# Self-attention: the position bias moved from a VectorE add into bf16 products on TensorE, and the shift by the maximum from GpSimd into ScalarE's exponential

## The chip, the cores and the metric

The kernel runs on one core of one Trainium2 chip. The metric is the device time of one execution in microseconds (us); less is better. The core has TensorE (matmuls, weight loads), VectorE (elementwise work and reductions), ScalarE (activations), GpSimd (elementwise work, no access to PSUM here) and SyncE (starts DMAs). Each engine works through its own queue in order, and semaphores tie the queues together.

## The reference, cut to what matters

A decoder of two layers over 32 sequences of 128 tokens, 128 features, 16 heads of 8. The first layer is causal self-attention with a position bias, cross-attention over 77 context tokens and a mixture of 8 experts; the second is linear attention, sampled (deformable) cross-attention and a spiking feed-forward part. After each a residual and a layer norm. The part that changes:

```python
att = jnp.einsum('bqhd,bkhd->bhqk', q, k) * scale
att = att / temperature
rel = pos[None, :] - pos[:, None]
bias = slopes[:, None, None] * rel[None, :, :]
bias = jnp.where(causal[None, :, :], bias, -jnp.inf)
att = att + bias[None, :, :, :]
w = jax.nn.softmax(att, axis=-1)
y = jnp.einsum('bhqk,bkhd->bqhd', w, v)
```

## The kernel before, in words

The 32 sequences form 8 groups of B = 4. A group goes through the first layer ("x" steps, functions `first`) and then, in the next round, through the second ("y" steps, functions `second`). `run` interleaves the two by the list `ORDER`, which `schedule` writes out by hand: after each x step stand the y steps of the group before. So round 0 has x steps alone, rounds 1 to 7 have both, and a last round y steps alone. Every engine walks through the same list, in that order.

Self-attention is the 22 steps `("a1", i)`, function `attention` with s = 1 on each engine. A step handles a chunk of 4 heads of one sequence (HC = 4, 16 chunks a group) as a pipeline over i:

- GpSimd (L852) masks the keys of chunk i + 2 by head into one of four `KM` buffers, so that one product gives four heads.
- TensorE computes the scores of chunk i, `[128 queries, 4 x 128 keys]`, into PSUM bank i % 2; then the transposes of the probabilities of chunk i - 4 (L492, bank 2), then the products with the values of chunk i - 5 (bank 3). At i = 11, 15, 19 and 21 the output product of a sequence comes first.
- VectorE takes chunk k = i - 1: it adds the bias out of PSUM into `Pq` (L981), which frees the bank, and takes the maximum over each head's keys (L984).
- GpSimd subtracts that maximum from `Pq` (L879).
- ScalarE takes the exponential of chunk i - 2 in place (L701), copies the transposes of chunk i - 4 out of PSUM (L690), and every fourth step the value products (L717). VectorE then divides by the sums (L995, L996) for the output product.

Between these stand the y steps: normalization of the layer before, linear attention (`kv4`, `elu`, `kvsum`, `nd`, `ratio`, `y4`; steps 2 to 7), its layer norm (steps 8 and 10), the query and offsets of the sampled attention (`q5`, `off`; steps 12, 13) and the places to sample (`scale5`, `place`; VectorE only, steps 14, 15, 16 and 18), whose result TensorE transposes in step 20. f32 products show as two matmul instructions each in the trace.

The cross-attention (steps `a2`, s = 2) uses the same functions with 77 keys and no bias, and keeps its way of working. Its steps run beside the sampled attention's heads.

Of the kernel before, what the change touches and what calls it, by code (L numbers as in the profile page):

```python
# [8 lines left out]
BF16 = mybir.dt.bfloat16  # L9
I32 = mybir.dt.int32  # L10
ALU = mybir.AluOpType
ACT = mybir.ActivationFunctionType
AX = mybir.AxisListType.X

P = 128
D = 128
H = 16
# [157 lines left out]
def decoder(nc, a, out):  # L175
    NB = a["x"].shape[0]
    G = NB // B
    with ExitStack() as ctx:  # L178
        def sb(name, shape, dt=F32):
            return ctx.enter_context(nc.sbuf_tensor(name, shape, dt))  # L180
# [4 lines left out]
        def signal(name, per, start=0):  # L185
            return Signal(sem(name), per, start)
# [80 lines left out]
        w5_off = sb("w5_off", [D, P])  # L267
        bias1 = sb("bias1", [P, H, P])
        pick = sb("pick", [NKP, HHS, NKP], F16)
# [96 lines left out]
        max_ready = signal("row_maxima_ready", NCHUNK)  # L366
        shifted = signal("scores_shifted", NCHUNK)
        probs = signal("probabilities_ready", 2 * NCHUNK)
        o_ready = signal("attention_output_ready", 2 * B)
# [23 lines left out]
        NZ = 12  # L393
        NPREP = 7
        chain = {"x": signal("vector_chain", CHAIN[0]), "y": signal("vector_chain2", CHAIN[1])}
# [4 lines left out]
        def _(sp):  # L400
# [25 lines left out]
            def first(g, step):  # L426
                if step == "load":
                    src_x, src_c = group(a["x"], g, P), group(a["ctx_1024"], g, NKEY)
                    sp.wait_ge(inputs_used.sem, inputs_used.at(g, 0))
                    sp.dma_start(xin[:, :, :], src_x).then_inc(x_loaded.sem, 16)  # L430
                    sp.dma_start(ctxin[:, :, :], src_c).then_inc(c_loaded.sem, 16)
                elif step == "prep1" and g is START:
                    sp.dma_start(bias1[:, :, :], a["c_bias1"]).then_inc(bias_loaded, 16)
                    load_late()
# [11 lines left out]
        def _(pe):  # L446
# [25 lines left out]
            def attention(g, s, i):  # L472
# [8 lines left out]
                if i < NCHUNK:  # L481
                    b = i // NCH
                    pe.wait_ge(km_ready.sem, km_ready.at(g, (s - 1) * NCHUNK + i + 1))
                    pe.wait_ge(em(("S", s, i)), bank_free(g, ("S", s, i)))
                    mm(ap(("S", s, i))[:, 0:HC * nk], qT[:, b * P:(b + 1) * P], KM[:, i % 4, :, 0:nk])\
                        .then_inc(wr(("S", s, i)), 1)
                if 4 <= i < NCHUNK + 4:
                    k = i - 4
                    pe.wait_ge(probs.sem, probs.at(g, (s - 1) * NCHUNK + k + 1))
                    pe.wait_ge(em(("PT", s, k)), bank_free(g, ("PT", s, k)))  # L490
                    for n in range(HC):
                        m = pe.transpose(ap(("PT", s, k))[0:nk, n * P:(n + 1) * P], Pq[:, k % 4, n, 0:nk],  # L492
                                         ident[:, :])
                    m.then_inc(wr(("PT", s, k)), 1)
# [14 lines left out]
            def first(g, step):  # L509
                if step == ("a1", 0) and g is START:  # L510
                    pe.wait_ge(zeroed, NZ)
                if step == "kv2" and g is START:
                    pe.wait_ge(w2_loaded, 16 * NLOAD[1])
# [173 lines left out]
        def _(act):  # L687
# [4 lines left out]
            def attention(g, s, i):  # L692
                nk = (P, NKEY)[s - 1]
                if 2 <= i < NCHUNK + 2:

                    k = i - 2
                    if s == 1:
                        act.wait_ge(shifted.sem, shifted.at(g, k + 1))
                    else:
                        act.wait_ge(em(("S", s, k)), product_read(g, ("S", s, k)))  # L700
                    act.activation(Pq[:, k % 4, :, 0:nk], Pq[:, k % 4, :, 0:nk], ACT.Exp).then_inc(probs.sem, 1)  # L701
# [95 lines left out]
        def _(pool):  # L797
# [58 lines left out]
            def first(g, step):  # L856
# [15 lines left out]
                elif step[0] in ("a1", "a2"):  # L872
                    s, i = 1 if step[0] == "a1" else 2, step[1]
                    if i + 2 < NCHUNK:
                        mask_keys(g, s, i + 2)
                    if s == 1 and 1 <= i < NCHUNK + 1:
                        k = i - 1
                        pool.wait_ge(max_ready.sem, max_ready.at(g, k + 1))
                        pool.tensor_tensor(Pq[:, k % 4, :, :], Pq[:, k % 4, :, :],  # L879
                                           mx[:, k % 4, :].unsqueeze(2).broadcast_to([P, HC, P]), ALU.subtract)\  # L880
                            .then_inc(shifted.sem, 1)
                    if i in (9, 13):
                        b = (i - 1) // 4
                        pool.wait_ge(wr(("PV", s, b - 2)), product_done(g, ("PV", s, b - 2)))
                        values(g, s, b)
                    if i == LAST:
                        inverse_deviation(g, var_ready, rs_ready, s)
                elif step == "end":
                    inverse_deviation(g, var_ready, rs_ready, 3)
# [23 lines left out]
        def _(dve):  # L913
# [10 lines left out]
            prep(dve.tensor_scalar(qscale1[:, :], qscale1[:, :], float(E) ** -0.5, None, ALU.mult))  # L924
            prep(dve.tensor_tensor(qbias1[:, :], b1_qk[:, 0:1], qscale1[:, :], ALU.mult))
            prep(dve.tensor_scalar(b5_q[:, :], b5_q[:, :], 0.5 * float(E) ** -0.5, None, ALU.mult))

# [42 lines left out]
            def attention(g, s, i):  # L970
                nk = (P, NKEY)[s - 1]
                if 1 <= i < NCHUNK + 1:
                    k = i - 1
                    c = k % NCH
                    name = ("S", s, k)
                    dve.wait_ge(wr(name), product_done(g, name))
                    if k >= 4:
                        dve.wait_ge(wr(("PT", s, k - 4)), product_done(g, ("PT", s, k - 4)))
                    src = ap(name)[:, 0:HC * nk].rearrange("p (h k) -> p h k", h=HC)
                    if s == 1:  # L980
                        dve.tensor_tensor(Pq[:, k % 4, :, :], src, bias1[:, c * HC:(c + 1) * HC, :], ALU.add)\  # L981
                           .then_inc(em(name), 1)
                        dve.wait_ge(em(name), product_read(g, name))
                        dve.tensor_reduce(mx[:, k % 4, :], Pq[:, k % 4, :, :], AX, ALU.max)\  # L984
                           .then_inc(max_ready.sem, 1)
                    else:
# [78 lines left out]
            def first(g, step):  # L1065
                half_now[0] = "x"
                if step == "prep1" and g is START:
                    dve.wait_ge(bias_loaded, 16)
                if step == "prep2" and g is START:
# [236 lines left out]


def constants():

# [3 lines left out]
    rel = q[None, :] - q[:, None]  # L1313
    bias = np.where(rel[:, None, :] <= 0, slopes[None, :, None] * rel[:, None, :], np.float32(-1e30))
    key = np.arange(NKP) - 1 - NCTR
    pick = np.zeros((NKP, HHS, NKP), np.float16)
    for j in range(HHS):
# [5 lines left out]
        "ident": np.eye(P, dtype=np.float32),  # L1323
        "bias1": bias.astype(np.float32),
        "ramp": np.tile(np.arange(-NS // 2, NS - NS // 2 - 1, dtype=np.float32), (P, H)),
# [58 lines left out]
```

## Time and profile before

| what | before |
|---|---|
| median of 3 runs | 2053.29 us (2050.6 to 2055.49) |
| the profiled execution | 2053.6 us |
| its span, first to last instruction | 2051.8 us |
| TensorE busy | 1768.9 us (86%) |
| VectorE busy | 1387.1 us (68%) |
| ScalarE busy | 1007.3 us (49%) |
| GpSimd busy | 632.3 us (31%) |

In the rows PE is TensorE, PEld its weight loads, DVE VectorE, ACT ScalarE, POOL GpSimd. Matmuls overlap, so the busy time of PE is an upper bound on its work; what a matmul costs in a full stream is better read from the starts of neighbours than from its duration. A timeline row gives the start and the length in us, the engine, the line, the operation, out<-in, the shape, how many instructions were merged, and in brackets the idle time before it with what ended that.

### The profile page before, as it was taken

The page shows a single profiled execution, that of the slowest core. Times are in us where ns is not written, and L with a number is a line of the kernel's source. Part 1 is how long each engine was busy: PE and PEld are TensorE (multiplying, and loading weights), DVE is VectorE, ACT ScalarE, POOL GpSimd, SP SyncE. Part 2 cuts the span into 40 slices and gives each one's busy share as a digit, 9 for nine tenths or more (in the row PEclk, how much of TensorE's full clock was granted, in tenths as well). Part 3 has the DMA queues.
Part 4 walks back from the last instruction along what each step waited for, and adds up shares of the span by engine and source line. Part 5 has one row for each costly group of instructions (what it writes and reads, how often), then busy time and mean ns, then how long its engine had stood idle before and what let it go on. Part 6 is the DMA issues. An engine that isn't in the chain of part 4 may idle for free. (4 is left out here: it accounts for less than half of the span.)

```text
span 2051.8 us, 40248 instructions
## 1 busy us (share of the span) xinstructions
PE 1768.9 (86%) x16160; PEld 1315.6 (64%) x16160; DVE 1387.1 (68%) x3215; ACT 1007.3 (49%) x1911; POOL 632.3 (31%) x915
## 2 busy tenths in 40 slices
PE   7889799997989879898899979999798987998583
PEld 4656667665767657666676657766576766766352
DVE  4534867677766877668675786767776687765465
ACT  4433466345663466434664346634566246643261
POOL 7303442054310733126320344205431073210020
PEclk9999999999999999999899999999999999999555
DMA  6000000000000000000000000000000000000000
GB/s 206 1 1 1 1 2 2 1 14 1 2 2 11 4 2 2 1 14 1 2 2 1 14 1 2 2 1 14 1 2 2 14 1 2 2 1 6 1 2 6
DMA packets 14623, 17.71 MB, mean 9 GB/s; under 512 B 1000, under 2 KB 11656, under 8 KB 14056
## 3 DMA queue, kind: packets, MB, share of 16 engines
q1 hardware_dynamic: 14440, 15.14, 2.4%
q8 instruction: 131, 2.15, 0.4%
q14 instruction: 52, 0.43, 0.1%
HBM read 13.04 MB, written 2.10 MB: 7 GB/s over the span
## 5 line engine op out<-in xcount | busy, mean ns | idle before, releaser
L780 ACT ACTIVATE hit<-ps,keys 96x512 bf16<-96x512 f32 x536 | 343.6, 680 | 110.9 <-PE ps L448 101.3
L448 PEld LDWEIGHTS ps<-tab,hit 96*128 96x128 bf16 x7680 | 297.6, 101 | 91.6 <-issue 31.4
L448 PE MATMUL ps<-uT,pick 96*96 96x512 f16 x640 | 287.0, 451 | 33.8 <-ACT hit L780 25.3
L905 POOL TENSOR_TENSOR scratch<-scratch 128x160 f32<-128x160 f32 x256 | 142.9, 560 | 496.7 <-DVE scratch L1189 496.7
L448 PE MATMUL ps<-tab,hit 96*128 96x32 bf16 x7680 | 295.6, 180 | 0.0
L448 PE MATMUL ps<-pt,VM 96*128 96x128 f32 (+1 forms) x2048 | 281.9, 284 | 10.2 <-issue 10.2
L448 PEld LDWEIGHTS ps<-pt,VM 96*128 96x128 f32 (+1 forms) x2048 | 259.6, 199 | 16.5 <-issue 14.4
L752 ACT ACTIVATE hT<-ps 128x512 f32<-128x512 f32 x256 | 151.2, 597 | 233.2 <-PE ps L448 233.1
L448 PE MATMUL ps<-xT,w_fc 128*128 128x512 f32 x512 | 245.9, 619 | 21.3 <-ACT hT L752 21.3
L448 PE MATMUL ps<-KM,qT 128*128 128x308 f32 (+1 forms) x512 | 230.8, 541 | 36.9 <-POOL KM L852 11.5
L842 POOL TENSOR_TENSOR vare<-mv,power 128x4 f32<-128x4 f32 x48 | 9.6, 201 | 773.2 <-DVE mv L959 773.2
L448 PEld LDWEIGHTS ps<-w_proj,hT 128*128 128x128 f32 x2048 | 235.9, 192 | 16.3 <-issue 16.2
L1189 DVE TENSOR_TENSOR scratch<-ps,w 128x320 f32<-128x320 f32 x256 | 124.4, 488 | 171.8 <-PE ps L448 171.2
L448 PE MATMUL ps<-w_proj,hT 128*128 128x128 f32 x2048 | 237.8, 275 | 0.0
L852 POOL TENSOR_TENSOR KM<-kT,early 128x512 f32<-128x512 f32 (+1 forms) x256 | 222.7, 880 | 15.0 <-PE ps L448 9.6
L701 ACT ACTIVATE Pq<-Pq 128x512 f32<-128x512 f32 (+1 forms) x256 | 139.4, 545 | 175.2 <-POOL Pq L879 159.2
L492 PEld LDWEIGHTS ps<-early,Pq 128*77 128x77 f32 (+1 forms) x1024 | 126.1, 148 | 140.0 <-ACT Pq L701 72.1
L492 PE MATMUL ps<-early,Pq 128*77 128x128 f32 (+1 forms) x1024 | 162.8, 283 | 55.5 <-ACT pt L690 41.1
L690 ACT COPY pt<-ps 128x512 f32<-128x512 f32 (+1 forms) x256 | 148.3, 579 | 123.5 <-PE ps L492 120.6
L448 PEld LDWEIGHTS ps<-xT,w_fc 128*128 128x128 f32 x512 | 88.3, 197 | 140.1 <-ACT hT L752 97.6
L879 POOL TENSOR_TENSOR Pq<-Pq,mx 128x512 f32<-128x512 f32 x128 | 139.0, 1086 | 116.8 <-DVE mx L984 116.6
L448 PEld LDWEIGHTS ps<-KM,qT 128*128 128x128 f32 x512 | 82.0, 196 | 71.4 <-issue 33.2
(162 smaller groups left out, 2378.6 us busy)
## 6 DMA issues: line engine op xcount, KB each, us to landing
xin<-in_x_dram SPq DMA_DIRECT2D x8, 256.0 KB, 3.4
w_fc<-in_L_ffn_fc_w_dram SPq DMA_DIRECT2D x1, 2048.0 KB, 21.7
out_dram<-xs SPq DMA_DIRECT2D x16, 128.0 KB, 1.8
late<-in_late_dram SPq DMA_DIRECT2D x1, 1453.0 KB, 11.4
ctxin<-in_ctx_dram SPq DMA_DIRECT2D x8, 154.0 KB
hT<-in_mask_BxS_if_dram SPq DMA_DIRECT2D x1, 1232.0 KB, 13.3
bias<-in_c_bias_dram SPq DMA_DIRECT2D x1, 1024.0 KB, 8.4
pick<-in_c_pick_dram SPq DMA_DIRECT2D x1, 720.0 KB, 17.1
```

What stands on the lines that cost most here:

```text
L448: return pe.matmul(o, lhsT, rhs, start=start, stop=stop)
L492: m = pe.transpose(ap(("PT", s, k))[0:nk, n * P:(n + 1) * P], Pq[:, k % 4, n, 0:nk], ident[:, :])
L690: act.copy(dst, ap(name) if src is None else src).then_inc(em(name), 1)
L701: act.activation(Pq[:, k % 4, :, 0:nk], Pq[:, k % 4, :, 0:nk], ACT.Exp).then_inc(probs.sem, 1)
L752: act.activation(hT[:, e % 2, c, :], ap(name), ACT.Gelu).then_inc(em(name), 1)
L780: act.activation(hit[:, j % NHIT, :], ap(("hit", j))[0:NKP, :], ACT.Relu, bias=hitbias[:, :]).then_inc(em(("hit", j)), 1)
L842: pool.tensor_tensor(vare[:, :], mv[:, :, 1], power[:, 1, :], ALU.add).then_inc(done.sem, 1)
L852: pool.tensor_tensor(KM[:, i % 4, :, 0:nk], spread_rows(kT[:, b * nk:(b + 1) * nk], HC), headmask[:, c * HC:(c + 1) * HC].unsqueeze(2).bro ...
L879: pool.tensor_tensor(Pq[:, k % 4, :, :], Pq[:, k % 4, :, :], mx[:, k % 4, :].unsqueeze(2).broadcast_to([P, HC, P]), ALU.subtract)\
L905: pool.tensor_tensor(kvs[:, h % HH, 2 * p:2 * p + 2, :, :].rearrange("q b n e -> q (b n) e"), gwt[:, k % 4, :, :, 0, :].rearrange("q b n e ...
L1189: dve.tensor_tensor(gwt[:, k % 4, :, :, :, :].rearrange("q t n s e -> q t (n s) e"), src, bc(w, 2 * E), ALU.mult).then_inc(em(name), 1)
```

## The change

The bias array changes its form: 16 heads of f32 (128 x 16 x 128) become 32 blocks of bf16 (128 x 32 x 128, the same bytes). The f32 slopes times distances are split into three bf16 parts whose sum is exact: a high part for all heads, and a middle and a low part for the even heads alone, as the others need none. TensorE adds them in PSUM ahead of the scores as products with a bf16 identity: one of 512 columns, two of 256 into the even heads' columns. VectorE's add and its wait go, and its maximum reads PSUM and comes out negated. GpSimd's subtraction goes. ScalarE takes the exponential out of PSUM into `Pq`, head by head, with the negated maximum as the bias operand, one step earlier than before (chunk i - 1 at step i); the last of the four frees the score bank. ScalarE takes over VectorE's wait for the transposes of four chunks back. TensorE waits once for the bias load, as VectorE did, and for the identity's cast.

```diff
@@ SyncE
-                    sp.dma_start(bias1[:, :, :], a["c_bias1"]).then_inc(bias_loaded, 16)
+                    sp.dma_start(bias1[:, :, :].bitcast(U16), a["c_bias1"]).then_inc(bias_loaded, 16)
@@ TensorE, attention
-                    mm(ap(("S", s, i))[:, 0:HC * nk], qT[:, b * P:(b + 1) * P], KM[:, i % 4, :, 0:nk])\
+                    scores = ap(("S", s, i))[:, 0:HC * nk]
+                    if s == 1:
+                        c = i % NCH
+                        rough = scores.rearrange("p (h t k) -> p h t k", h=HC // 2, t=2)[:, :, 0, :]
+                        mm(scores, ident16[:, :], bias1[:, c * HC:(c + 1) * HC, :], stop=False)
+                        for part in (2, 3):
+                            at = (part * NCH + c) * (HC // 2)
+                            mm(rough, ident16[:, :], bias1[:, at:at + HC // 2, :], start=False, stop=False)
+                    mm(scores, qT[:, b * P:(b + 1) * P], KM[:, i % 4, :, 0:nk], start=(s == 2))\
                         .then_inc(wr(("S", s, i)), 1)
                 if 4 <= i < NCHUNK + 4:
                     k = i - 4
-                    pe.wait_ge(probs.sem, probs.at(g, (s - 1) * NCHUNK + k + 1))
+                    if s == 1:
+                        pe.wait_ge(em(("S", s, k)), product_read(g, ("S", s, k)))
+                    else:
+                        pe.wait_ge(probs.sem, probs.at(g, k + 1))
@@ TensorE, first
                 if step == ("a1", 0) and g is START:
                     pe.wait_ge(zeroed, NZ)
+                    pe.wait_ge(bias_loaded, 16)
+                    pe.wait_ge(prepared, 5)
@@ ScalarE, attention
-                if 2 <= i < NCHUNK + 2:
+                if s == 1 and 1 <= i < NCHUNK + 1:
+
+                    k = i - 1
+                    name = ("S", s, k)
+                    if k >= 4:
+                        act.wait_ge(wr(("PT", s, k - 4)), product_done(g, ("PT", s, k - 4)))
+                    act.wait_ge(max_ready.sem, max_ready.at(g, k + 1))
+                    for n in range(HC):
+                        m = act.activation(Pq[:, k % 4, n, :], ap(name)[:, n * P:(n + 1) * P], ACT.Exp,
+                                           bias=mx[:, k % 4, n:n + 1])
+                    m.then_inc(em(name), 1)
+                if s == 2 and 2 <= i < NCHUNK + 2:
 
                     k = i - 2
-                    if s == 1:
-                        act.wait_ge(shifted.sem, shifted.at(g, k + 1))
-                    else:
-                        act.wait_ge(em(("S", s, k)), product_read(g, ("S", s, k)))
+                    act.wait_ge(em(("S", s, k)), product_read(g, ("S", s, k)))
...
@@ GpSimd, first
-                    if s == 1 and 1 <= i < NCHUNK + 1:
-                        k = i - 1
-                        pool.wait_ge(max_ready.sem, max_ready.at(g, k + 1))
-                        pool.tensor_tensor(Pq[:, k % 4, :, :], Pq[:, k % 4, :, :],
-                                           mx[:, k % 4, :].unsqueeze(2).broadcast_to([P, HC, P]), ALU.subtract)\
-                            .then_inc(shifted.sem, 1)
@@ VectorE
+            prep(dve.tensor_copy(ident16[:, :], ident))
...
-                    if k >= 4:
+                    if s == 2 and k >= 4:
                         dve.wait_ge(wr(("PT", s, k - 4)), product_done(g, ("PT", s, k - 4)))
                     src = ap(name)[:, 0:HC * nk].rearrange("p (h k) -> p h k", h=HC)
                     if s == 1:
-                        dve.tensor_tensor(Pq[:, k % 4, :, :], src, bias1[:, c * HC:(c + 1) * HC, :], ALU.add)\
-                           .then_inc(em(name), 1)
-                        dve.wait_ge(em(name), product_read(g, name))
-                        dve.tensor_reduce(mx[:, k % 4, :], Pq[:, k % 4, :, :], AX, ALU.max)\
-                           .then_inc(max_ready.sem, 1)
+                        dve.tensor_reduce(mx[:, k % 4, :], src, AX, ALU.max, negate=True).then_inc(max_ready.sem, 1)
...
-                if step == "prep1" and g is START:
-                    dve.wait_ge(bias_loaded, 16)
@@ constants, on the host
-        "bias1": bias.astype(np.float32),
+        "bias1": np.concatenate([high, middle[:, 0::2], low[:, 0::2]], 1),
```

## Rows read from the trace of the kernel before

**Rows 1.** Busy time of each engine by stage: us, busy (instructions), granted clock, DMA.

```profile
28.00:50.50 22.50, 21.97 (x142) 16.65 (x141) 16.10 (x25) 13.73 (x29) 20.60 (x24) 1.00 0.29 77
...
1647.20:1689.70 42.50, 37.58 (x211) 26.88 (x212) 36.62 (x62) 20.84 (x44) 35.02 (x41) 1.00 0.00 1
1689.70:1713.00 23.30, 15.16 (x100) 12.63 (x99) 20.59 (x46) 9.06 (x22) 3.44 (x4) 0.93 0.00 1
```

**Rows 2.** Groups by form: VectorE in 1645.9 to 1713.9, then the whole run's subtraction.

```profile
L984 DVE TENSOR_REDUCE mx<-Pq 128x4 f32<-128x512 f32 x16 | 11.0, 686 | 0.6
L981 DVE TENSOR_TENSOR Pq<-ps,bias 128x512 f32<-128x512 f32 x16 | 10.9, 681 | 1.1 <-PE ps L448 1.0
...
L879 POOL TENSOR_TENSOR Pq<-Pq,mx 128x512 f32<-128x512 f32 x128 | 139.0, 1086 | 116.8 <-DVE mx L984 116.6
```

**Rows 3.** Timeline of the stage alone, TensorE, then VectorE's first bias add.

```profile
17.90 1.96 PE L448 MATMUL ps<-KM,qT 128*128 128x512 f32 x4 [0.65 <-ACT cT L690]
...
29.18 1.02 PE L448 MATMUL ps<-KM,qT 128*128 128x512 f32 x2
...
31.37 1.02 PE L448 MATMUL ps<-KM,qT 128*128 128x512 f32 x2
32.23 0.60 PE L492 MATMUL ps<-early,Pq 128*128 128x128 f32 x4
32.67 1.06 PE L448 MATMUL ps<-pt,VM 128*128 128x128 f32 x8
...
50.57 1.02 PE L448 MATMUL ps<-KM,qT 128*128 128x512 f32 x2
...
19.14 0.69 DVE L981 TENSOR_TENSOR Pq<-ps,bias 128x512 f32<-128x512 f32 x1 [11.43 <-PE ps L448]
```

**Rows 4.** Timeline of the last shared stage: ScalarE, VectorE, TensorE.

```profile
1655.53 0.66 ACT L767 ACTIVATE scratch<-ps 128x512 f32<-128x512 f32 x1
...
1662.49 0.42 DVE L1257 TENSOR_SCALAR scratch<-ps 128x256 f32<-128x256 f32 x1 [0.79 <-PE ps L448]
...
1665.08 0.68 DVE L981 TENSOR_TENSOR Pq<-ps,bias 128x512 f32<-128x512 f32 x1
...
1688.69 1.06 PE L448 MATMUL ps<-w_off,qT 128*128 128x128 f32 x8
...
1706.57 0.54 PE L448 MATMUL ps<-early,oT 128*128 128x128 f32 x2 [0.57 <-DVE oT L996]
```

**Rows 5.** Timeline of the same stage's end: VectorE's sampling places.

```profile
1691.22 0.49 DVE L1139 TENSOR_TENSOR scratch<-ps,rows 128x320 f32<-128x320 f32 x1
...
1694.91 1.73 DVE L1126 TENSOR_TENSOR scratch<-scratch 128x320 f32<-128x320 f32 x2
...
1697.20 0.49 DVE L1126 TENSOR_TENSOR scratch<-scratch 128x320 f32<-128x320 f32 x1
...
1700.83 2.40 DVE L1126 TENSOR_TENSOR scratch<-scratch,glen 128x320 f32<-128x320 f32 x3
```

**Rows 6.** Timeline of the same stage's end: GpSimd.

```profile
1687.26 1.04 POOL L852 TENSOR_TENSOR KM<-kT,early 128x512 f32<-128x512 f32 x1
...
1695.08 1.22 POOL L879 TENSOR_TENSOR Pq<-Pq,mx 128x512 f32<-128x512 f32 x1 [4.20 <-DVE mx L984]
1700.80 1.04 POOL L879 TENSOR_TENSOR Pq<-Pq,mx 128x512 f32<-128x512 f32 x1 [4.50 <-DVE mx L984]
```

**Rows 7.** Nearest rows for new operations: 16-bit products (timeline); ScalarE groups by form.

```profile
1714.28 0.60 PE L448 MATMUL ps<-uT,pick 96*96 96x512 f16 x2
1715.70 0.42 PE L448 MATMUL ps<-uT,pick 96*96 96x512 f16 x1 [0.82 <-ACT hit L780]
...
L717 ACT COPY pv<-ps 64x128 f32<-64x128 f32 x16 | 4.1, 259 | 1.4 <-PE ps L448 1.3
...
L690 ACT COPY xT<-ps 128x512 f32<-128x512 f32 x2 | 1.2, 585 | 4.2 <-PE ps L453 4.2
...
L770 ACT ACTIVATE qT<-ps,late 128x512 f32<-128x512 f32 x1 | 0.7, 688 | 0.0
```

More of the change, by code:

```diff
@@ L10 @@
 I32 = mybir.dt.int32
+U16 = mybir.dt.uint16
 ALU = mybir.AluOpType
@@ L267, in decoder @@
         w5_off = sb("w5_off", [D, P])
-        bias1 = sb("bias1", [P, H, P])
+        bias1 = sb("bias1", [P, 2 * H, P], BF16)
+        ident16 = sb("ident16", [P, P], BF16)
         pick = sb("pick", [NKP, HHS, NKP], F16)
@@ L366, in decoder @@
         max_ready = signal("row_maxima_ready", NCHUNK)
-        shifted = signal("scores_shifted", NCHUNK)
-        probs = signal("probabilities_ready", 2 * NCHUNK)
+        probs = signal("probabilities_ready", NCHUNK)
         o_ready = signal("attention_output_ready", 2 * B)
@@ L393, in decoder @@
         NZ = 12
-        NPREP = 7
+        NPREP = 8
         chain = {"x": signal("vector_chain", CHAIN[0]), "y": signal("vector_chain2", CHAIN[1])}
@@ L973, in attention @@
                     k = i - 1
-                    c = k % NCH
                     name = ("S", s, k)
                     dve.wait_ge(wr(name), product_done(g, name))
-                    if k >= 4:
+                    if s == 2 and k >= 4:
                         dve.wait_ge(wr(("PT", s, k - 4)), product_done(g, ("PT", s, k - 4)))
@@ L1305, in _, with upper_half @@
             run(dve, first, second)
+def upper_half(t):
+    bits = t.view(np.uint32)
+    half = ((bits + 0x7FFF + ((bits >> 16) & 1)) >> 16).astype(np.uint16)
+    back = (half.astype(np.uint32) << 16).view(np.float32)
+    masked = t < -1e29
+    return half, np.where(masked, np.float32(0), t - back).astype(np.float32)
 def constants():
@@ L1314, in constants @@
     bias = np.where(rel[:, None, :] <= 0, slopes[None, :, None] * rel[:, None, :], np.float32(-1e30))
+    bias = bias.astype(np.float32)
+    high, rest = upper_half(bias)
+    middle, rest = upper_half(rest)
+    low, rest = upper_half(rest)
+    assert not rest.any() and not middle[:, 1::2].any() and not low[:, 1::2].any()
     key = np.arange(NKP) - 1 - NCTR
```

## The prediction

> **What bounds the kernel now.** I read the busy table by stage first, then the groups of the stage that changes, then the timelines of each engine in it. The changed stage runs eight times: once alone (group 0, nothing beside it) and seven times beside the second layer of the group before. Alone, between 28 and 50 us, TensorE is busy 21.97 of 22.50 us at full clock [rows 1]: it is the bound there, and a step takes 2.19 us (29.18 to 31.37), of which the scores take 0.86, the transposes 0.44 and the value products 0.89 [rows 3]. Beside the second layer the first 42.5 us have TensorE busy 37.6 and VectorE 36.6, so neither has much room; in the last 23.3 us VectorE is busy 20.6 and TensorE only 15.2 [rows 1]. There VectorE's string of sampling-place arithmetic leads to the end: TensorE's last steps wait for it. The seven shared stages follow one list, so I work out the last and multiply by 7. Times below are from the span's start.
>
> **Prices.** *VectorE* loses the bias add: 0.68 us, 0.72 to the next start, since the maximum waited for it; the maximum keeps 0.69 [rows 2]. It now reads PSUM; the add also read 512 PSUM columns in 0.68, so I take 0.69 (0.60 to the next instruction). *GpSimd* loses 128 subtractions of 1.09 [rows 2], on average 1.04 of them on its queue per step. *ScalarE*: one exponential of 512 columns becomes four of 128 columns with a bias operand. Four PSUM copies of 128 columns are 0.26 each, and a bias operand makes 0.69 of 0.59 at 512 columns, 0.10 more [rows 7]. Four without overlap: 4 x 0.36 = 1.44; without the price of the bias 1.04. I take 1.26, near the middle, and keep 1.04 and 1.44 as ends; at 1.44 the sum below would lose about 3 us. The Trainium skill ("ScalarE: Activation LUTs", What ACT_TABLE_LOAD costs) has 280 ns + 0.833 ns a column with a pointer bias and 93 ns of overlap back to back; an estimate from that page is 1.27 for the four, and the sum by it is the one below.
>
> *TensorE* gains three bf16 products a step: 512 + 256 + 256 = 1024 columns. The f32 scores are two instructions of 0.43 for 512 columns each [rows 3]. Two 16-bit products of 512 columns start 0.18 apart (0.60 for both, 0.42 for one alone [rows 7]), which makes 0.36 the lower end; at the f32 pace it would be 0.86, the upper end. I take 0.45: half the f32 pace for the two-byte operand is 0.43, and 0.02 for changing weights. The score slot becomes 1.31. The 384 identity loads lie under the products ahead of them.
>
> *Waits.* A score bank (there are two) is now free after maximum and exponential, not after the add. Behind that wait TensorE holds the transposes and value products of the same step; behind ScalarE's wait for the maximum lie the copy of the transposes and, every fourth step, that of the value products. The loop is: scores readable 0.38 after their slot (17.90 to 19.14 at a slot of 0.86 [rows 3]), maximum 0.69, exponential 1.26, 0.12 taken for the way back to TensorE: 1.31 + 0.38 + 0.69 + 1.26 + 0.12 = 3.8 us for two steps. That is under 2 x 2.64, so it bites only where second-layer work on VectorE or ScalarE stands between. ScalarE's new wait for the transposes four steps back costs nothing, since they end a step earlier. TensorE's new wait for the bias load: VectorE used that array at 19.14 before [rows 3], 1.24 after the first scores began; the same bytes on the same queue place cost 0 to 1.24 once, taken as 0. The one identity cast and the fewer signals: nothing.
>
> **The stage alone.** Before, GpSimd's two passes paced the first steps and scores 6 began at 29.18 [rows 3]. After, the loop paces them: scores 2 wait for exponential 0 (about 21.4), scores 4 for exponential 2 (24.8), scores 6 start at 29.1. No gain there. From scores 6 to 15 nine steps of 1.31 + 0.44 + 0.89 = 2.64 and two output products of 0.3 are 24.4, so scores 15 start at 53.45 against 50.57 [rows 3]: +2.9. The tail is ScalarE and TensorE in turn; the exponential moves one step earlier and takes 0.4 back. **+2.5 us.**
>
> **The stage beside the second layer.** The start is as before up to ScalarE's last linear-attention activation, which ended at 1656.19 (1655.53 + 0.66 [rows 4]) and ends 0.2 later now (its products wait for the first exponential). The next exponential starts at 1656.3. From there the chain is: exponential 2 (1.26 + 0.12), scores 4, transposes 0.44, key sums (1024 f32 columns, 1.72), scores 5, 1.33 of transposes and value products, first half of the normalizer products to VectorE (1.15), ratio 2.59 (1662.49 to 1665.08 [rows 4]), maximum 5 0.6, exponential 5 1.4, scores 7, then TensorE without a real gap: steps 7 to 13 with their y products, 1.31 + 1.33 each, plus 0.9 (output of linear attention), 0.3, 0.44, 1.75 (sampling query both ways), and 0.9 for the offsets. Step by step the offsets end at 1692.4. Before they ended at 1689.6 (1688.69 + 0.9 [rows 4]): **2.8 us later on TensorE.** Nine score slots on this chain carry the 0.45; GpSimd's wait ahead of the second normalization, and VectorE's passes, are what it gets back.
>
> But before, VectorE read the offsets only at 1691.22 [rows 5], being the later of the two. After it reads them at 1692.65: +1.43. From there to the third output product (1691.22 to 1706.57 [rows 4, 5]) VectorE works without a gap, and two things go. Two bias adds: 2 x 0.72 = 1.44. And two collisions: the two-input SBUF operations of 320 columns take 0.49 (0.525 to the next), but a pair of them took 1.73 in place of 1.02 and a triple 2.40 in place of 1.54 [rows 5], each just when GpSimd ran a subtraction (1695.08 for 1.22, 1700.80 for 1.04), while its last key masking started at 1687.26 [rows 6]. Without subtractions nothing of GpSimd lies there: 0.71 + 0.86 = 1.57. So 1.43 - 1.44 - 1.57 = -1.6 us at the third output product. ScalarE's copy of the value products that VectorE needs is done 1 us sooner, so VectorE still leads; what follows (copy, last transposes, last value products, division) has its old length. **-1.6 us, seven times -11.2.**
>
> **Sum.** 2.5 - 11.2 = -8.7. The profiled execution took 2053.6 (span 2051.8 and 1.8 around it), 0.3 over the median: 2045. Some 58 us of work go onto TensorE and 87 plus 139 leave two other engines, and yet the answer is small, as it rests on which engine is late where.
>
> **Rivals.** *No change.* VectorE's strings stay long: the collisions come from the remaining maskings instead. Then the 1.57 is not won: 0 x 7 + 2.5, 2056. For it: maskings remain and start when scores end, later than now. Against it: the last masking is issued three steps ahead of the string.
>
> *Slower: the bias products fill TensorE.* Place: the score slot; price 0.86 in place of 0.45, so 0.41 over 9 x 7 + 16 = 79 slots that lie on the chain: +32, 2077. It decides from 8.7 / 79 = 0.11 us over my slot price, which is close. For it: TensorE is full in the stage alone and nearly so in the first part of the shared one [rows 1]. Against: the 16-bit rows. One mechanism for it: the two 256-column products write two runs of 128 columns with a gap between, and no row of the kernel before has a product with a gap in its output. The Trainium skill ("PSUM — Partial Sum Buffer", Specifications) states that any non-contiguous access pattern slows matmuls significantly; by that rule it would be this rival.
>
> *Faster still.* With products of 0.36 (0.09 x 79 = 7) and exponentials of 1.04 (about 0.5 x 7 = 3.5) the time is 2034; the chain over TensorE leaves no more. For it speaks the 16-bit pair [rows 7], against it that these three products change the weights and the number format.
>
> **From these to the numbers.** A measurement of this kernel tells about 0.2%, 4.1 us, from no change. My forecast 0.55 with a gain that holds (2034 to 2049); no change 0.20; slower 0.25 (the slot price, or a chain over ScalarE longer than mine). The range runs from 2033 to 2062, which takes in both ends of ScalarE's price, the lower one of TensorE's, a slot price up to 0.66, and the rival without the collisions.
>
> **What would show it.** Right: in the stage alone a step of about 2.64 with TensorE full; the group of scores by some 0.45 longer a step; four exponentials in about 1.26; the offsets some 3 us later after the stage's start, yet the third output product sooner by 1.6; the place arithmetic at an even 0.49; shared stages about 1.6 us shorter than 66. Wrong: score slots over 1.42, TensorE waiting for exponentials at most steps (in place of three or four in the shared stage), place operations still over 0.6 on average, or a change outside this stage.

## The result, and the profile after

The changed kernel takes **2061.78 us** (median of 20 runs, 2051.55 to 2069.18) against 2053.73 (20 runs, 2050.27 to 2060.01) for the kernel before on the same chips. The ratio is 1.0034 with a 95% interval of 1.0021 to 1.0047: slower by 0.34%, where I had forecast 2045, faster by 0.4%. Its profiled execution took 2061.75, span 2059.9 with a mean granted clock of 0.924; the one before had a span of 2051.8 and 0.928.

The page of the changed kernel: busy time by engine, the granted clock in 40 slices, and the groups of the two operations that do the work now.

```profile
PE 1816.0 (88%) x16544; PEld 1346.8 (65%) x16544; DVE 1280.8 (62%) x3088; ACT 1073.6 (52%) x2295; POOL 501.5 (24%) x787
...
PEclk9999999998999999999899999999899999999655
...
L716 ACT ACTIVATE Pq<-ps,mx 128x128 f32<-128x128 f32 x512 | 146.7, 375 | 82.1 <-DVE mx L997 70.9
...
L997 DVE TENSOR_REDUCE mx<-ps 128x4 f32<-128x512 f32 x128 | 87.1, 685 | 86.6 <-PE ps L449 86.1
```

The work moved as the diff says: VectorE's add and GpSimd's subtraction [rows 2] are gone, the maximum costs 685 ns out of PSUM where it cost 686 out of SBUF, and TensorE and ScalarE hold more.

Where did the 8 us come from? I cut both traces at landmarks that a round has once: ScalarE's activation of the keys (start of self-attention) and VectorE's last residual add of self-attention and of cross-attention. Stage lengths in us, from differences of those start times; the first round is the one alone:

| | round 0 | 1 | 2 | 3 | 4 | 5 | 6 | 7 |
|---|---|---|---|---|---|---|---|---|
| self-attention, before | 51.63 | 68.62 | 68.68 | 68.67 | 69.98 | 68.61 | 68.64 | 68.66 |
| self-attention, after | 53.61 | 66.71 | 68.06 | 68.25 | 68.06 | 68.25 | 67.88 | 68.24 |
| cross-attention, before | 49.45 | 88.85 | 89.37 | 89.36 | 91.63 | 89.35 | 89.37 | 89.37 |
| cross-attention, after | 50.87 | 88.24 | **93.80** | 89.38 | **93.80** | 89.40 | **93.79** | 89.39 |

Self-attention sums to 533.49 before and 529.06 after: 4.4 won (2.0 lost in the round alone, 6.4 won in the seven shared ones). Cross-attention (with the second layer's sampled attention beside it), in which the change touches no instruction, sums to 676.75 and 688.67: 11.9 lost. The rest differs by some 0.5, and -4.4 + 11.9 + 0.5 is the 8 between the spans. So the change wins a little in its own stage and loses more in the one behind it, nearly all of it in rounds 2, 4 and 6. Two neighbouring rounds in the trace of after, 2 and 3, busy time by stretch (us, busy (instructions) of PE, weight loads, VectorE, ScalarE, GpSimd; granted clock): first the whole stage, slow and fast, then the start of each.

```profile
498.54:592.34 93.80, 85.47 (x1164) 65.30 (x1163) 61.50 (x134) 62.66 (x120) 30.89 (x54) 0.91 0.01 2
744.89:834.27 89.38, 81.32 (x1164) 64.47 (x1163) 61.50 (x134) 61.85 (x120) 30.90 (x54) 0.98 0.01 2
...
498.50:503.00 4.50, 3.16 (x17) 1.63 (x16) 2.65 (x14) 3.48 (x7) 1.22 (x2) 1.00 0.00 0
503.00:520.10 17.10, 15.74 (x159) 9.20 (x160) 4.53 (x9) 8.84 (x14) 7.55 (x14) 0.50 0.00 1
...
744.90:749.40 4.50, 3.16 (x16) 1.65 (x15) 2.65 (x14) 3.53 (x7) 1.22 (x2) 1.00 0.00 0
749.40:764.50 15.10, 13.74 (x234) 9.78 (x234) 7.02 (x14) 10.99 (x20) 8.95 (x17) 1.00 0.01 2
```

The stage has the same 1164 matmuls and the same 61.50 us of VectorE in both. What differs is 17.1 us at a granted clock of 0.50 (1.2 GHz), from 503.0. In 17.1 us TensorE gets 159 matmuls done there; in the fast round it does 234 in 15.1. Its timelines on both sides of the fall, slow round, then fast round (start, us, count, and idle time before with its releaser):

```profile
501.15 0.42 PE L449 MATMUL ps<-uT,pick 96*96 96x512 f16 x1 [0.82 <-ACT hit L802]
...
502.34 0.42 PE L449 MATMUL ps<-uT,pick 96*96 96x512 f16 x1 [0.20 <-ACT hit L802]
502.92 0.57 PE L449 MATMUL ps<-uT,pick 96*96 96x512 f16 x1 [0.16 <-ACT hit L802]
503.28 0.53 PE L449 MATMUL ps<-tab,hit 96*128 96x32 bf16 x12
503.65 0.64 PE L449 MATMUL ps<-uT,pick 96*96 96x512 f16 x1
...
504.45 0.64 PE L449 MATMUL ps<-uT,pick 96*96 96x512 f16 x1
...
747.50 0.42 PE L449 MATMUL ps<-uT,pick 96*96 96x512 f16 x1 [0.82 <-ACT hit L802]
...
748.69 0.42 PE L449 MATMUL ps<-uT,pick 96*96 96x512 f16 x1 [0.20 <-ACT hit L802]
749.27 0.42 PE L449 MATMUL ps<-uT,pick 96*96 96x512 f16 x1 [0.16 <-ACT hit L802]
749.52 0.46 PE L449 MATMUL ps<-tab,hit 96*128 96x32 bf16 x12
749.88 0.42 PE L449 MATMUL ps<-uT,pick 96*96 96x512 f16 x1
...
750.46 0.42 PE L449 MATMUL ps<-uT,pick 96*96 96x512 f16 x1
```

Both rounds run the same instructions with the same waits. Head 0 of the sampled attention is thin: each selection product waits for an activation of ScalarE, 0.82, then 0.16 to 0.20 each. One round keeps its clock through it, the other does not. The 20 runs of after fit this: the one of 2051.55 had a mean granted clock of 0.929, the one of 2069.18 had 0.917.

### The profile page after: what moved, and what is told of

Its sections match the earlier page's. It is cut to its first block and busy times, and to the rows that moved or that the text cites. A ratio compares the mean times of both kernels' runs of the same rounds, so it can differ in the third digit from the quotient of the medians.

```text
span 2059.9 us, 41160 instructions
## 1 busy us (share of the span) xinstructions
PE 1816.0 (88%) x16544; PEld 1346.8 (65%) x16544; DVE 1280.8 (62%) x3088; ACT 1073.6 (52%) x2295; POOL 501.5 (24%) x787
## 5 line engine op out<-in xcount | busy, mean ns | idle before, releaser
L449 PE MATMUL ps<-uT,pick 96*96 96x512 f16 x640 | 293.9, 462 | 33.8 <-ACT hit L802 25.3
L716 ACT ACTIVATE Pq<-ps,mx 128x128 f32<-128x128 f32 x512 | 146.7, 375 | 82.1 <-DVE mx L997 70.9
L997 DVE TENSOR_REDUCE mx<-ps 128x4 f32<-128x512 f32 x128 | 87.1, 685 | 86.6 <-PE ps L449 86.1
L1099 DVE SCALAR_TENSOR_TENSOR xb<-ps,gw,xb 128x128 f32<-128x128 f32 x224 | 63.1, 344 | 95.0 <-PE ps L449 94.8
```

The costliest lines, as they stand in the source:

```text
L449: return pe.matmul(o, lhsT, rhs, start=start, stop=stop)
L716: m = act.activation(Pq[:, k % 4, n, :], ap(name)[:, n * P:(n + 1) * P], ACT.Exp, bias=mx[:, k % 4, n:n + 1])
L997: dve.tensor_reduce(mx[:, k % 4, :], src, AX, ALU.max, negate=True).then_inc(max_ready.sem, 1)
L1099: m = dve.scalar_tensor_tensor(out=ys[:, b, :], in0=ap(name)[:, b * P:(b + 1) * P], scalar=gw[:, b, e:e + 1], in1=(ys if e else xs)[:, b, ...
```

## The experiments

My **theory**: the change itself does roughly what I priced; the loss is the clock that falls in head 0 of the stage behind, because that head now starts at other moments. The **rivals**: the bf16 products bring the loss by themselves, by their load on TensorE; or the stage's own end has a cost that I did not see. "Filler" below is a product whose result nobody uses, put where TensorE waits; "idle pass" is a VectorE reduction of a constant array into a scratch row. Neither changes what the kernel computes. Each ratio is to the kernel before on the same chip; stage lengths are those of one profiled execution, and code is cut to the lines that change.

| kernel | median us | ratio to before (95%) | self-attention alone / shared | cross-attention, shared rounds |
|---|---|---|---|---|
| after | 2061.78 | 1.0034 (1.0021 to 1.0047) | 53.6 / 66.7 to 68.3 | 88.2 to 93.8 |
| fill_after | 2045.22 | 0.9947 (0.9935 to 0.9959) | 54.3 / 66.7 to 68.3 | 88.4 to 89.6 |
| fill_before | 2048.97 | 0.9968 (0.9956 to 0.9980) | 51.8 / 68.6, twice 70.0 to 71.0 | 88.4 to 89.6 |
| tail_after | 2067.36 | 1.0060 (1.0047 to 1.0073) | 54.0 / 67.2 | 91.1 to 93.9 |
| fill_both_after | 2037.52 | 0.9916 (0.9903 to 0.9930) | 54.1 / 67.2 | 88.4 to 90.2 |
| fill_both_before | 2048.45 | 0.9974 (0.9963 to 0.9986) | 52.7 / 68.6, once 70.1 | 88.4 to 89.5 |
| bias_only | 2054.71 | 1.0001 (0.9993 to 1.0010) | 53.3 / 69.0 | 88.8 to 89.3 |
| exp_only | 2069.67 | 1.0068 (1.0055 to 1.0081) | 52.3 / 68.5 to 70.1 | 88.2 to 91.8 |
| products_only | 2078.52 | 1.0116 (1.0102 to 1.0130) | 54.8 / 71.7 to 72.5 | 88.9 to 91.7 |
| shift1_before | 2053.99 | 1.0001 (0.9992 to 1.0010) | 51.1 / 68.7, once 70.1 | 88.2 to 89.4 |
| shift2_before | 2068.13 | 1.0074 (1.0057 to 1.0092) | 51.1 / 69.0 and 71.3 | 88.9 and 93.8 |
| pause_before | 2055.24 | 0.9988 (0.9979 to 0.9997) | 51.7 / 69.2, twice 70.6 to 71.6 | 88.8, once 91.0 |
| pause_after | 2064.08 | 1.0029 (1.0016 to 1.0041) | 54.6 / 67.3 to 68.8 | 87.6 to 93.1 |

### Filler in head 0: fill_after, fill_before

```diff
+ if h == 0:
+     pe.wait_ge(em(("G", 0, 1)), bank_free(g, ("G", 0, 1)))
  for n in range(NS):
      if h < H:
          spread(g, h * NS + n)
+     if h == 0:
+         for _ in range(2):
+             mm(ap(("G", 0, 1))[0:NKP, :], pick[:, 0, :], uT[:, 0, :])
```

> The changed kernel with ten extra 16-bit products of 512 columns of TensorE in head 0 of the sampled attention (two behind each of its five selection products, into a bank that nothing reads), where TensorE otherwise waits 0.2 to 0.8 us at a time for ScalarE. Theory (clock): the change itself makes the eight self-attention stages some 4 us shorter in sum, and the loss is the clock in the stage behind, which falls to the lower level for 17 us in three rounds (93.8 in place of 89.4 us). With TensorE not idle there the lower stretch shrinks or goes: cross-attention stages at 89.4 us or a little over in all rounds, 2048 to 2054. Rival (the products themselves, or a clock that does not answer to what TensorE does there): unchanged or slower by the extra products, 2060 to 2068.

> The kernel before with the same ten extra products. Theory (clock): little to win, since its cross-attention stages are at 89.4 us already but for one (91.6): 2049 to 2056. Rival: slower by the extra products, up to 0.2 us a gap, 2056 to 2066.

The timeline of TensorE in the same place of fill_after:

```profile
499.74 3.78 PE L449 MATMUL ps<-uT,pick 96*96 96x512 f16 x16
503.35 0.46 PE L449 MATMUL ps<-tab,hit 96*128 96x32 bf16 x12
503.66 0.40 PE L449 MATMUL ps<-uT,pick 96*96 96x512 f16 x1
```

One solid block of products stands where the waits were, and the gathers behind it keep 0.46 us for twelve. No round has 93.8 any more. Of the 21 us between the two spans, 14.3 lie in cross-attention (688.67 to 674.41), 1.8 in self-attention, 4.0 behind the last round's cross-attention (249.40 to 245.39), where only the second layer is left, and 1.1 ahead of the first round. The time, 2045, is below the 2048 to 2054 that I expected. The kernel before gains from the same filler too, 6.4 us (2055.34 to 2048.97 on the same chip), more than I expected; 3.6 of them lie behind the last round's cross-attention (249.36 to 245.77). With the filler in both kernels cross-attention sums to 674.4 after and 674.1 before: the 11.9 between them are gone, and the change is 3.7 us faster. So the loss of the changed kernel is shown to be this clock.

### Filler at the end of self-attention, alone and with the first: tail_after, fill_both_after, fill_both_before

```diff
+ if s == 1 and NCHUNK + 1 <= i < NCHUNK + 4 and g is not START:
+     pe.wait_ge(em(("S", s, NCHUNK - 2)), product_read(g, ("S", s, NCHUNK - 2)))
+     for _ in range(6 if i == NCHUNK + 1 else 2):
+         mm(ap(("S", s, NCHUNK - 2))[0:NKP, :], pick[:, 0, :], uT[:, 0, :])
  if 4 <= i < NCHUNK + 4:
      k = i - 4
```

> The changed kernel with the extra products at the stage's end alone, none in head 0. Theory: shared self-attention stages 66.5 to 67.2 us; the clock of the stage behind falls in some rounds as in the changed kernel (its idle stretch in head 0 is untouched), so cross-attention stages of 92 to 94 us in some rounds; 2045 to 2060. Rival (the lower clock in the stage behind comes from the idle stretch at the end of self-attention): cross-attention stages at 89.4 in all rounds, 2035 to 2045.

> The changed kernel with the extra products in head 0, and ten more at the end of the shared self-attention stages: six ahead of the transposes of step 17 and two ahead of those of steps 18 and 19, into the first score bank, whose scores have been read by then. Theory (clock at the stage's end): the third output product waits for transposes and value products that run at the lower clock; at the higher it comes 1 to 1.5 us sooner, as forecast (-1.6 against before), so shared self-attention stages take 66.5 to 67.2 us in place of 68.2, and the time is 5 to 10 us under the run with head 0 alone (2045): 2035 to 2041. Rival (the stage's end hangs on VectorE or ScalarE, not on the clock): stages at 68.2 or more, 2045 to 2052.

> The kernel before with the same extra products in both places. Theory: before, the third output product waits for VectorE's place arithmetic, so a faster TensorE at the stage's end wins nothing there: shared stages stay at 68.6, and the time is that of the kernel before with head 0 alone (2049), 2046 to 2052. Rival: it gains as much from the end as the changed kernel does, 2040 to 2045.

TensorE near the third output product, in after and then in fill_both_after (whose self-attention starts 19.16 us earlier):

```profile
1709.88 0.63 PE L504 MATMUL ps<-early,Pq 128*128 128x128 f32 x4 [1.69 <-ACT pt L704]
1710.78 1.52 PE L449 MATMUL ps<-pt,VM 128*128 128x128 f32 x8 [0.27 <-issue]
1712.10 1.06 PE L504 MATMUL ps<-early,Pq 128*128 128x128 f32 x4
1712.95 1.92 PE L449 MATMUL ps<-pt,VM 128*128 128x128 f32 x8
1714.66 0.45 PE L449 MATMUL ps<-early,oT 128*128 128x128 f32 x2
```

```profile
1691.66 1.13 PE L449 MATMUL ps<-pt,VM 128*128 128x128 f32 x8 [0.27 <-issue]
1692.63 0.60 PE L449 MATMUL ps<-uT,pick 96*96 96x512 f16 x2
1693.07 0.60 PE L508 MATMUL ps<-early,Pq 128*128 128x128 f32 x4
1693.50 1.06 PE L449 MATMUL ps<-pt,VM 128*128 128x128 f32 x8
1694.43 0.46 PE L449 MATMUL ps<-early,oT 128*128 128x128 f32 x2
```

With the filler the four transposes and eight value products take 0.60 and 1.06, without it 1.06 and 1.92, and the output product comes at 1713.59 on after's scale against 1714.66. All shared stages shrink to 67.2. Before the change the same filler wins nothing (68.6): VectorE sets the end there, and a faster TensorE meets its wait. Alone, the tail filler makes the kernel slower all the same, 2067 where I expected at most 2060: every cross-attention behind it takes 91.1 to 93.9. A gain of 1 us ahead of the thin head is lost several times over in it. Nor does the fall in head 0 come from a low clock just ahead of it: in round 2 of tail_after the granted clock is 1.00 from 490.0 to 501.9, up to the residual add, and yet 0.50 from 506.7 to 523.7. With both fillers the changed kernel takes 2037.52, the best of all, and beats both kernels; between the two kernels with both fillers lie 10.9 us in favour of the change.

### The change in parts: products_only, bias_only, exp_only

The first adds three bf16 products of zeros, later overwritten, to the kernel before. The second takes the bias through TensorE but keeps one exponential of 512 out of SBUF, VectorE subtracting the maximum. The third keeps VectorE's add and replaces GpSimd's subtraction by four exponentials with a bias operand, out of SBUF and one step earlier. (The diffs leave out indices and waits; bias_only's exponential and the moved step are not shown.)

```diff
# products_only, against before
+ mm(whole, ident16[:, :], blank16[:, :, :])
+ for _ in range(2):
+     mm(rough, ident16[:, :], blank16[:, 0:HC // 2, :])
  mm(ap(("S", s, i))[:, 0:HC * nk], qT[:, b * P:(b + 1) * P], KM[:, i % 4, :, 0:nk])
# bias_only, against after
- dve.tensor_reduce(mx, src, AX, ALU.max, negate=True)
+ dve.tensor_reduce(mx, src, AX, ALU.max)
+ dve.tensor_tensor(Pq, src, bc(mx, nk), ALU.subtract)
# exp_only, against before
- pool.tensor_tensor(Pq, Pq, mx.unsqueeze(2).broadcast_to([P, HC, P]), ALU.subtract)
+ for n in range(HC):
+     act.activation(Pq[n], Pq[n], ACT.Exp, bias=mx[n])
```

> The kernel before with three bf16 products of 512, 256 and 256 columns ahead of each chunk's scores in the same bank, which the scores overwrite: the change's load on TensorE without its relief elsewhere. Theory: 0.434 us a step: stage alone 2.62 us a step where GpSimd does not pace it, so +3 to +5 there; shared stages: TensorE was late by 2.8 us at the offsets and VectorE's string follows: +1.4 to +3 each, 70 to 71.7 us; 2066 to 2080 with the clock of the stage behind on top. Rival (TensorE has the room): 2053 to 2058.

> Only the bias part: the three bf16 products on TensorE as in the change, but VectorE takes the maximum and subtracts it, both from PSUM (two passes of 0.69, as many as before), and ScalarE one exponential of 512 columns from SBUF; no GpSimd subtraction. Theory: stage alone at 2.62 us a step, as in the change; shared stages lose VectorE's relief (1.4 us behind the offsets) but keep that of the collisions: 68.5 to 70.5 us; the time 2055 to 2072, with the clock of the stage behind deciding within that. Rival (products are the whole loss): the same 2062 as the change, and lower clock stretches as there.

> Only the exponential part: VectorE adds the bias into SBUF as before and takes the negated maximum; GpSimd's subtraction goes; ScalarE takes four exponentials of 128 columns from SBUF with the maximum as bias, one step earlier. Theory: no products, so the stage alone keeps 2.19 us a step; shared stages get rid of the two collisions (1.6 us) : 66 to 67.5 us against 68.7; 2040 to 2050 if the clock of the stage behind stays as before, up to 2060 if it falls in some rounds. Rival (the exponentials cost what GpSimd gave): 2053.

The load alone costs 3.1 in the stage alone and 3.6 in each shared stage: TensorE has no room for it. In after the relief of VectorE and GpSimd pays that back and 1.4 more at full clock (68.6 to 67.2). With the bias alone on TensorE the two nearly cancel (69.0), and the stage behind stays at 88.8 to 89.3 in every round; in products_only, with the same load, it sums to 676.8, as before (676.7): so the bf16 products by themselves do not bring the 17 us. exp_only missed what I expected of it (2040 to 2050, at most 2060) by a wide margin: its stage is 1 us longer, and the stage behind lost some 2.3 in five rounds. Where its own stage grew, its round 6 shows: the offsets start 46.1 us after the stage's start, before 44.3. VectorE's adds waited 4.1 us for transposes there (before, for none [rows 2]), and ScalarE, with four exponentials in 1.28 out of SBUF, was busy 28.2 of 42.5 us against 20.8 [rows 1]; that this load made the transposes late is likely, but not shown. Without collisions VectorE's third division is still 0.3 sooner (60.5 after the start in place of 60.8), but TensorE, late and at a mean clock of 0.93, brings the third output product at 63.1 in place of 62.2. One row of its VectorE timeline settles a step:

```profile
1467.57 1.54 DVE L1124 TENSOR_TENSOR scratch<-scratch,glen 128x320 f32<-128x320 f32 x3
```

Same adds on VectorE, no subtraction on GpSimd, and the triple takes 1.54 where it took 2.40 [rows 5].

### Moving the start of the thin head, without the change: shift1_before, shift2_before, pause_before, pause_after

One or two idle passes of 0.6 us on VectorE, in the sampling-place string (shift) or ahead of the last residual add (pause). TensorE's instructions stay as they are. The diff is that of shift, with `times` 1 or 2. A kernel with three passes ahead of the residual add, pause3_before, gave no time.

```diff
  elif part == 2:
+     for n in range(times):
+         dve.tensor_reduce(stillmx[:, n, :], per_batch(still[:, :], HC), AX, ALU.max)
      tt(ib, ia, L, ALU.mult)
```

> The kernel before with one idle pass of VectorE over 512 columns (0.6 us, result not used) in front of the third part of the place arithmetic, which is on VectorE's unbroken string that sets the end of the shared stage: shared self-attention 69.3 us in place of 68.7, TensorE's work and order unchanged. Theory (where the lower clock falls hangs on when the round's thin stretches come): cross-attention stages leave 89.4 us in several rounds, for 91 to 94 or for 88.4; the time off the line by 4 us or more. Rival (the clock hangs on the work alone): 7 x 0.6 = 4.2 us over before, cross-attention at 89.4 throughout.

> The same with two passes, 1.2 us: shared self-attention 69.9 us. Theory: as above, and not twice the difference of the run with one pass. Rival: 8.4 us over before, cross-attention at 89.4 throughout.

> The kernel before with one pass of VectorE over 512 columns (0.6 us, its result is not used) ahead of the last residual of self-attention: the round gets longer by 0.6 us, nothing else changes, TensorE has the same work and order. Theory (where the lower clock falls hangs on when the round's thin stretches come, so a shift alone moves it): cross-attention stages no longer 89.4 us in all rounds but 91 to 94 in some; the time more than the 8 x 0.6 = 4.8 us over before, 2060 to 2075. Rival (the clock hangs on the change's work alone): +4.8, 2057 to 2060, cross-attention at 89.4.

> The changed kernel with the one pass of 0.6 us: its fast rounds take 242.3 us or so, as those of the kernel before, in place of 241.8. Theory: fewer rounds with 93.8 us of cross-attention than the three of the changed kernel, so the time grows by less than 4.8 us, or falls: 2052 to 2064. Rival: +4.8, 2066 to 2069.

One pass in the string moved nothing, so shift1_before was no test of either forecast. Its trace shows why: the pass ran beside GpSimd's subtraction at the usual 0.68, and the triple behind it, which before collided with that subtraction for 2.40 [rows 5], took 1.81.

```profile
1699.19 0.68 DVE L1161 TENSOR_REDUCE stillmx<-still 128x4 f32<-128x512 f32 x1
1699.78 1.81 DVE L1129 TENSOR_TENSOR scratch<-scratch,glen 128x320 f32<-128x320 f32 x3
```

Behind two passes the triple takes 1.53, as with no subtraction at all: 1.2 us of passes make the third division only 0.35 later (61.17 after the stage's start, before 60.82). Yet they cost 14 us. Busy time by stretch in shift2_before, then its TensorE timeline:

```profile
751.52:845.25 93.73, 85.38 (x1164) 65.35 (x1163) 61.50 (x135) 62.61 (x120) 30.91 (x54) 0.91 0.01 2
756.30:773.40 17.10, 15.74 (x169) 9.37 (x165) 4.54 (x9) 8.71 (x15) 7.55 (x14) 0.50 0.01 2
```

```profile
754.13 0.42 PE L450 MATMUL ps<-uT,pick 96*96 96x512 f16 x1 [0.82 <-ACT hit L782]
...
755.89 0.42 PE L450 MATMUL ps<-uT,pick 96*96 96x512 f16 x1 [0.16 <-ACT hit L782]
756.15 0.48 PE L450 MATMUL ps<-tab,hit 96*128 96x32 bf16 x12
756.51 0.66 PE L450 MATMUL ps<-uT,pick 96*96 96x512 f16 x1
```

The same 93.7, the same 17.1 us at 0.50, behind the same waits, in every second round, and not one product of the change in the kernel. In these rounds the end of self-attention runs at the lower clock for longer too (71.3 in place of 69.0), so the thin head begins another 2.3 later. A shift in time is thus enough to bring the fall, and the change shifts the head as well; that it is the start of the head alone that decides is my reading of this. The pauses did not sharpen it: pause_before moved the residual add but, save in two early rounds, not the length of the round (242.3), so it lay beside other work and was no test; pause_after made other rounds slow than after has (93.1, 92.6, 92.7 and 91.0, one of 87.6 among them), no fewer of them, at much the same ratio, 1.0029. Which start is a bad one I could not predict, and that stays open.

## Why the prediction was wrong

**Prices: right.** The stage alone in after, TensorE:

```profile
28.64 0.60 PE L449 MATMUL ps<-bias,ident 128*128 128x512 bf16 x3
29.08 1.02 PE L449 MATMUL ps<-KM,qT 128*128 128x512 f32 x2
29.94 0.60 PE L504 MATMUL ps<-early,Pq 128*128 128x128 f32 x4
30.37 1.06 PE L449 MATMUL ps<-pt,VM 128*128 128x128 f32 x8
31.27 0.60 PE L449 MATMUL ps<-bias,ident 128*128 128x512 bf16 x3
```

The three products take 0.44 (29.08 - 28.64; forecast 0.45) and a step 2.63 (31.27 - 28.64; forecast 2.64). The stage alone became 2.0 longer (forecast 2.5), in kernels with the same round 0 between 51.1 and 52.7 before and between 53.6 and 54.3 after. Four exponentials take 1.14 (forecast 1.26), from ScalarE's timeline near the end of the last shared stage:

```profile
1708.12 1.14 ACT L716 ACTIVATE Pq<-ps,mx 128x128 f32<-128x128 f32 x4 [1.60 <-DVE mx L997]
```

The slower rival, a slot price of 0.86, did not happen. Its condition, products that write two runs with a gap, shows no price here: the whole product of 512 takes 0.22 to the next start (28.64 to 28.86), each gapped one of 256 takes 0.11, and whole 16-bit products of 512 start 0.22 apart too (1714.28 and 1714.50 in the trace of before); an f32 one takes 0.43. The 0.18 and the lower end of 0.36 in the prediction were a misreading of [rows 7]: a difference of two lengths, not of two starts. The Trainium skill ("PSUM — Partial Sum Buffer", Specifications) says that a non-contiguous access pattern slows matmuls significantly; the measurement decides, and for this pattern it does not.

**The chain of the shared stage: right up to VectorE.** Taking 8.42 off, by which the last stage starts later, the offsets end at 1692.0 (forecast 1692.4; before 1689.6 [rows 4]). VectorE's sampling-place arithmetic at the stage's end:

```profile
1703.66 1.01 DVE L1136 TENSOR_TENSOR scratch<-scratch 128x320 f32<-128x320 f32 x2
...
1708.14 1.53 DVE L1136 TENSOR_TENSOR scratch<-scratch,glen 128x320 f32<-128x320 f32 x3
...
1711.79 0.95 DVE L1007 RECIPROCAL rden<-pv 128x128 f32<-128x128 f32 x1
1712.78 0.29 DVE L1008 TENSOR_TENSOR oT<-pv,rden 128x128 f32<-128x128 f32 x1
```

Pair and triple take 1.01 and 1.53 (1.73 and 2.40 before [rows 5]; forecast 1.02 and 1.54), so the collisions went with GpSimd's subtractions. exp_only shows it for the triple without the change's products (1.54), and shift1_before and shift2_before show it with the subtraction left in and the triple moved out of its way (1.81 and 1.53). The rival "no change" is out. Its cause fits what the Trainium skill ("SBUF — State Buffer", SBUF: two separate sides) states: a VectorE operation with two SBUF inputs and a GpSimd operation that reads SBUF share a port pair, which one of them holds for a whole instruction. The third division starts at 1703.4 on before's scale, 1.9 sooner than before (1705.24).

**The end of the shared stage: the first miss.** I wrote that VectorE still leads and that "what follows … has its old length". It does not: the divided values were ready at 1713.07, and the output product began at 1714.66, as TensorE was still at the transposes and value products of earlier chunks, at the lower clock. Of the forecast -1.6 only -0.3 came at this product (1706.24 against 1706.57 [rows 4]), and -0.4 to -0.8 in most shared stages; all seven won 6.4 in place of 11.2. The row with the clock of this stretch, 0.93 [rows 1], stood in front of me; I took it as a price that does not matter because VectorE set the end. That holds only until VectorE's part gets shorter. In round 1 of after the clock stayed at 1.00 over the stage's last 15 us, and that stage took 66.7. With the clock held by filler in both kernels the stage gives -1.4 (68.61 to 67.17), near the forecast.

**Outside the stage: the miss that set the sign.** My sum ended with the last residual add and took every other stage as unchanged; I had named "a change outside this stage" as what would prove me wrong, and gave it no term. It was +11.9: 4.4, 2.2 and 4.4 in rounds 2, 4 and 6 (in round 4 the kernel before had 91.63 itself) and 0.9 net in the others. Of these, the 1.4 of round 0, where no thin head runs, needs no change at all: round 0 of shift1_before has the attention instructions of the kernel before, and its cross-attention took 50.8 against 49.45. The cause of the large ones is shown by fill_after as the clock, and shift2_before shows that timing alone can bring it. The price per slow round follows from rows: 17.1 us at 0.50, in which a selection with its twelve gathers takes 0.80 (503.65 to 504.45) and at full clock 0.58 (749.88 to 750.46): 17.1 x (1 - 0.58 / 0.80) is 4.7, measured 4.4. The Trainium skill ("TensorE: Matmul & The Clock Gate", What's actually happening) states that the gate passes either half or all of the pulses, by how busy TensorE has been lately, and that its observation runs freely, not from the kernel's start. The rows agree with the first (0.50 and 1.00); the second would explain why the same instructions with the same waits fall in one round and not in the next, but no run here shows it.

The measured 2061.8 lies just inside the range (2033 to 2062) for a reason that none of my cases held.

## What to carry to other kernels

Where TensorE is near its limit, read the granted clock of every stage before and after, and treat any stretch in which it waits briefly for another engine as fragile: a change that moves its start can cost or give several us. Price an engine's slack at the clock that it has there, and ask again who leads once the leader gets faster. A few products without use in the waits of TensorE held the clock cheaply here (ten a round in head 0 and ten at the stage's end took the changed kernel from 2061.8 to 2037.5), and they show what the change itself is worth: with them in both kernels it is 10.9 us faster, not 8 slower. And look at what an inserted delay did: it can vanish in a collision that it takes away.

## What the runs showed of the hardware that I had not expected

- Waits of TensorE of 1.66, 0.82 and a few of 0.2 us can be followed by 17.1 us at half clock, in which TensorE is busy 15.74 of 17.10 us. Being busy by the profile's measure there did not bring the clock back at once.
- A VectorE triple of two-input operations that GpSimd's subtraction stretched to 2.40 took 1.81 behind an idle pass of 0.6 us and 1.53 behind two, so the first pass cost nothing. A delay of 0.35 us that was left cost 14 us of 2054, by the clock (2053.99 and 2068.13).
- Four exponentials of 128 f32 columns with a bias operand take 1.14 us out of PSUM (after) and 1.28 out of SBUF (exp_only).
- Runs of one and the same kernel spread by 17.6 us (2051.55 to 2069.18), in step with the mean granted clock (0.929 to 0.917).
